# A graph kernel: the last table of sums cleared later and on another queue, and edges transposed two tiles at a time

### Which function is being tuned?

```python
h = relu(layernorm(x))
edge_in  = concat([h[col], edge_attr], axis=1)
flow_out = segment_sum(mlp2(edge_in, Wo1, bo1, Wo2, bo2) * (row < col), row)
flow_in  = segment_sum(mlp2(edge_in, Wi1, bi1, Wi2, bi2) * (row > col), row)
return x + mlp2(concat([flow_in, flow_out], axis=1), Wn1, bn1, Wn2, bn2)
```

### What does the change do?

Three things are changed together. The late clearing takes 15 pieces and not nine (the whole last table), is issued on SyncE's queue, one piece a group from group 3 on, and the first 64 scatters use three tables. Transposes take two neighbouring tiles of edges at once (128 columns of features, from the loaded tile itself), so a group has two and not four; the copy that doubled each tile is gone, VectorE writes the masked half of the transposed tile and ScalarE an unmasked copy into the other half, and the first layer uses the weights `Wo1` and `Wi1 - Wo1`. The row of directions is stored once and not twice.

```diff
-LATE = 9
+LATE = 15
+AT_FIRST = 3
+ALONE = 64
+CLEAR_FROM = 3
...
+def table_of(n):
+    return n % AT_FIRST if n < ALONE else (n - ALONE) % TABLES
...
-                for d, (scale, bias) in enumerate(((-1.0, 1.0), (1.0, 0.0))):
-                    act.activation(dirs[:, b, d, :].rearrange("q (t p) -> q p t", t=TILES),
-                                   out_r[:, b, :].rearrange("q (p t) -> q p t", t=TILES),
-                                   ACT.Copy, scale=scale, bias=bias).then_inc(dirs_made, 1)
+                act.activation(dirs[:, b, :].rearrange("q (t p) -> q t p", t=TILES),
+                               out_r[:, b, :].rearrange("q (p t) -> q t p", t=TILES),
+                               ACT.Copy, scale=-1.0, bias=1.0).then_inc(dirs_made, 1)
...
+                if CLEAR_FROM <= i < CLEAR_FROM + LATE:
+                    clear_tables(sp, keep["zeros"], late_pieces, late_zeroed, i - CLEAR_FROM, i - CLEAR_FROM + 1)
...
-                nc.vector.tensor_tensor(maskedT[:, n % 2, :], ps_t[:], dir_sb[:, n % 4, :],
-                                        ALU.mult).then_inc(maskedT_made, 1)
+                for odd in range(2):
+                    came = slice(odd * FEAT, (odd + 1) * FEAT)
+                    last = nc.vector.tensor_tensor(
+                        by_tile(maskedT[FEAT:P, n % 2, :], odd),
+                        ps_t[came, :].rearrange("f (u e) -> f u e", e=P),
+                        by_tile(dir_sb[came, n % 4, :], odd), ALU.mult)
+                last.then_inc(maskedT_made, 1)
...
-                    nc.tensor.matmul(ps_h[:], keep["w_edge"][:], maskedT[:, b % 2, :], start=True, stop=False)
+                    nc.tensor.matmul(ps_h[:], keep["w_split"][:], maskedT[:, b % 2, :], start=True, stop=False)
...
-                    for t in range(TILES):
+                    for u in range(2):
                         last = nc.tensor.transpose(
-                            ps_t[:, t * P:(t + 1) * P],
-                            paired[:, a % PAIREDS, t, :, :].rearrange("p d f -> p (d f)"), ident[:])
+                            ps_t[:, u * P:(u + 1) * P],
+                            edges_sb[:, a % 4, 2 * u:2 * u + 2, :].rearrange("p t f -> p (t f)"), ident[:])
...
-            def pair(n):
-                act.wait_ge(edges_in[n % 4], turns(n))
-                if n >= PAIREDS:
-                    act.wait_ge(transposed, n - PAIREDS + 1)
-                act.activation(paired[:, n % PAIREDS, :, :, :], edges_sb[:, n % 4, :, :].unsqueeze(2)
-                               .to_broadcast([P, TILES, 2, FEAT]), ACT.Copy).then_inc(paired_made, 1)
+            def plain(n):
+                act.wait_ge(transposed, n + 1)
+                act.wait_ge(maskedT_made, n + 1)
+                for odd in range(2):
+                    last = act.activation(by_tile(maskedT[0:FEAT, n % 2, :], odd),
+                                          ps_t[odd * FEAT:(odd + 1) * FEAT, :]
+                                          .rearrange("f (u e) -> f u e", e=P), ACT.Copy)
+                last.then_inc(plain_made, 1)
...
-            clear_tables(pool, keep["zeros"], late_pieces, late_zeroed, 0, LATE)
...
-                    turn, c = divmod(TILES * k + t, TABLES)
+                    c = table_of(TILES * k + t)
+                    turn = dealt(c, TILES * k + t)
+                    if c == AT_FIRST and not turn:
+                        for zeroed in late_zeroed:
+                            pool.wait_ge(zeroed, 16 * LATE // CLEARING)
```

More of the change, by code:

```diff
@@ L53 @@
 SAMES = 5
-PAIREDS = 2
 BOTHS = 3
@@ L246, in gnn_kernel @@
     row_keys = dram("row_keys", (sh.blocks * P, 2 * GROUP), U16)
-    dir_rows = dram("dir_rows", (sh.blocks * P, 2 * GROUP), U8)
+    dir_rows = dram("dir_rows", (sh.blocks * P, GROUP), U8)
     order_keys = dram("order_keys", (sh.sorted_blocks * P, GROUP))
@@ L267, in gnn_kernel @@
             "w_edge": sb("w_edge", [P, HID]),
+            "w_split": sb("w_split", [P, HID]),
             "w_second": sb("w_second", [P, 2 * FEAT]),
@@ L308, with dealt @@
 PIECES = 2 * STEP + 1
+def table_of(n):
+    return n % AT_FIRST if n < ALONE else (n - ALONE) % TABLES
+def dealt(c, n):
+    alone = len(range(c, min(n, ALONE), AT_FIRST)) if c < AT_FIRST else 0
+    return alone + len(range(ALONE + c, n, TABLES))
 def landed(c, n):
-    return 16 * ((n - 1 - c) // TABLES + 1) if n > c else 0
+    return 16 * dealt(c, n)
 def load_nodes(eng, sh, x, x_sb, loaded):
@@ L385, in prepare @@
         rows_u = dst_i[:].bitcast(U16).rearrange("q b (k e) -> q b k e", k=2)
-        dirs_from = sums.shape[1] - 2 * NB * GROUP // (4 * FEAT)
+        dirs_from = sums.shape[1] - NB * GROUP // (4 * FEAT)
         dirs = sums[:, dirs_from:, :].rearrange("p j f -> p (j f)").bitcast(U8).rearrange(
-            "p (b k e) -> p b k e", k=2, e=GROUP)
+            "p (b e) -> p b e", e=GROUP)
         assert dirs_from >= 82 + SORTED * TILES // FEAT
@@ L466, in prepare @@
         block = ctx.enter_context(nc.Block())
-        N_WEIGHTS = 14
+        N_WEIGHTS = 16
         N_CONST = 9
@@ L526, in _ @@
                                  rows_u.rearrange("q b k e -> q b (k e)")).then_inc(rows_stored, 16)
-                    sp.wait_ge(dirs_made, 2 * NB)
-                    sp.dma_start(dir_rows.rearrange("(b q) k -> q b k", q=P),
-                                 dirs.rearrange("q b k e -> q b (k e)")).then_inc(rows_stored, 16)
+                    sp.wait_ge(dirs_made, NB)
+                    sp.dma_start(dir_rows.rearrange("(b q) e -> q b e", q=P), dirs).then_inc(rows_stored, 16)
             clear_tables(sp, keep["zeros"], pieces, tables_zeroed, EARLY + PER_STEP * steps, len(pieces))
@@ L591, in _ @@
                 (keep["w_edge"][0:FEAT, :], Wi1[FEAT:2 * FEAT, :]), (keep["w_edge"][FEAT:P, :], Wo1[FEAT:2 * FEAT, :]),
+                (keep["w_split"][0:FEAT, :], Wo1[FEAT:2 * FEAT, :]), (keep["w_split"][FEAT:P, :], Wi1[FEAT:2 * FEAT, :]),
                 (keep["w_second"][:, 0:FEAT], Wi2), (keep["w_second"][:, FEAT:2 * FEAT], Wo2),
@@ L762, in split_biases @@
                 dve.wait_ge(weights_in, 16 * N_WEIGHTS)
+                nc.vector.tensor_tensor(keep["w_split"][FEAT:P, :], keep["w_split"][FEAT:P, :],
+                                        keep["w_edge"][FEAT:P, :], ALU.subtract)
                 nc.vector.tensor_copy(b_parts[:, 0, :], b_row[:]).then_inc(biases_split, 1)
@@ L925, in edge_phase @@
         col = sb("col", [P, 4, 2 * TILES])
-        paired = sb("paired", [P, PAIREDS, TILES, 2, FEAT])
         onehot = sb("onehot", [P, 2, GROUP], BF16)
@@ L951, in edge_phase @@
         found_all = sb("found_all", [1, 1])
-        ps_t = ps("ps_t", [P, 512])
+        ps_t = ps("ps_t", [P, 2 * P])
         ps_h = ps("ps_h", [P, 512])
@@ L966, in edge_phase @@
         col_made = sem("col_made")
-        paired_made = sem("paired_made")
+        plain_made = sem("plain_made")
         onehot_made = sem("onehot_made")
@@ L1015, in stash_turns, with by_tile @@
             return 16 * (n // 2 + 1), 16 * ((n + 1) // 2)
+        def by_tile(row, odd):
+            return row.rearrange("f (u o e) -> f u o e", u=2, e=P)[:, :, odd, :]
         @block.sync
@@ L1022, in _ @@
                 if i >= 4:
-                    sp.wait_ge(paired_made, i - 3)
+                    sp.wait_ge(transposed, i - 3)
                 sp.dma_start(edges_sb[:, r, :, :].rearrange("p t f -> p (t f)"),
@@ L1030, in _ @@
                     sp.wait_ge(maskedT_made, i - 3)
[L1031 to L1034, removed]
+                sp.dma_start(dir_sb[:, r, :], dir_rows[group:group + 1, :].to_broadcast([P, GROUP])
+                             ).then_inc(keys_in[r], 16)
                 if plan.is_sorted[i]:
@@ L1151, in _ @@
                 if front:
-                    dve.wait_ge(keys_in[r], 3 * turns(i))
+                    dve.wait_ge(keys_in[r], 2 * turns(i))
                     if plan.scatters(i):
@@ L1203, in _ @@
                         for c in range(TABLES):
-                            dve.wait_ge(added[c], landed(c, TILES * (k - FLOWS + 1)))
+                            if dealt(c, TILES * (k - FLOWS + 1)):
+                                dve.wait_ge(added[c], landed(c, TILES * (k - FLOWS + 1)))
                     nc.vector.tensor_scalar(slot_u[:, k % FLOWS, :], kept[:, k % 2, :], spare[:, 0:1], None,
@@ L1278, in _ @@
                     pe.wait_ge(maskedT_made, b + 1)
+                    pe.wait_ge(plain_made, b + 1)
                     if b >= 1:
                         pe.wait_ge(hidden_made, b)
-                    nc.tensor.matmul(ps_h[:], keep["w_edge"][:], maskedT[:, b % 2, :], start=True, stop=False)
+                    nc.tensor.matmul(ps_h[:], keep["w_split"][:], maskedT[:, b % 2, :], start=True, stop=False)
                     pe.wait_ge(window_in[b % 4], turns(b))
@@ L1286, in _ @@
                 if plan.at(a):
-                    pe.wait_ge(paired_made, a + 1)
+                    pe.wait_ge(edges_in[a % 4], turns(a))
```

(27 more changed lines are left out.)

### What did one profiled run look like?

How to read it: one execution, slowest core, us unless ns; L and a number is a source line. 1 busy time by engine, 2 the same in 40 slices (tenths; PEclk the granted TensorE clock), 3 DMA queues, 4 the chain that set the end, 5 groups by cost and what they waited for, 6 DMA issues and landing times. The chain is left out here.

```text
span 4754.5 us, 120189 instructions
## 1 busy us (share of the span) xinstructions
PE 4241.1 (89%) x35383; PEld 3563.0 (75%) x35383; DVE 3738.6 (79%) x14871; ACT 3025.4 (64%) x6323; POOL 3786.9 (80%) x2349
## 2 busy tenths in 40 slices
PE   4588889999999999999999999999999999999965
PEld 3366668887778888778887878887788788888753
DVE  7466678877788888888888878888888888888865
ACT  5688886666666666666666766666666665555222
POOL 5388888888888888888888888888888888888860
PEclk8799999999999999999999999999999999999987
DMA  7788787777677777777767777767777776667567
GB/s 276 251 149 149 147 161 137 132 134 130 122 145 134 135 131 128 142 133 134 133 131 136 137 128 137 135 123 147 133 129 135 129 141 117 119 114 122 78 132 253
DMA packets 1081823, 674.89 MB, mean 142 GB/s; under 512 B 732592, under 2 KB 960821, under 8 KB 1078844
## 3 DMA queue, kind: packets, MB, share of 16 engines
q1 hardware_dynamic: 622520, 540.92, 41.6%
q0 software_dynamic: 331296, 79.09, 26.2%
q10 hardware_dynamic: 127370, 47.16, 4.0%
HBM read 493.24 MB, written 173.48 MB: 140 GB/s over the span
## 5 line engine op out<-in xcount | busy, mean ns | idle before, releaser
L1421 POOL DMA_INDIRECT flow<-flow_sb,slot_u x2296 | 3696.0, 1610 | 740.2 <-issue 640.8
L1233 PE MATMUL ps_s<-tile_sb,hot 128*128 128x193 bf16 x14988 | 1510.1, 248 | 166.2 <-DVE hot L1119 109.2
L1233 PEld LDWEIGHTS ps_s<-tile_sb,hot 128*128 128x128 bf16 x14988 | 1287.3, 99 | 237.7 <-DVE hot L1119 173.9
L1119 DVE TENSOR_SCALAR hot<-count,offset 128x768 bf16<-128x768 uint16 (+5 forms) x3278 | 1089.2, 391 | 9.1 <-PE ps_s L1233 3.8
L1271 PE MATMUL ps_z<-w_second,hidden 128*128 128x128 f32 x6256 | 873.4, 283 | 98.2 <-ACT hidden L1362 97.6
L1271 PEld LDWEIGHTS ps_z<-w_second,hidden 128*128 128x128 f32 x6256 | 773.1, 194 | 126.5 <-ACT hidden L1362 124.5
L1281 PE MATMUL ps_h<-maskedT,w_edge 128*128 128x512 f32 x1564 | 831.8, 614 | 15.6 <-DVE maskedT L1127 15.1
L1127 DVE TENSOR_TENSOR maskedT<-ps_t,dir_sb 128x512 f32<-128x512 f32 x782 | 533.9, 683 | 356.0 <-PE ps_t L1291 347.8
L1362 ACT ACTIVATE hidden<-ps_h 128x512 f32<-128x512 f32 x782 | 460.3, 589 | 377.0 <-PE ps_h L1284 375.1
L1161 DVE SCALAR_TENSOR_TENSOR same<-keys_sb,col,tri 128x128 f32<-128x128 uint16 x2296 | 668.3, 344 | 13.1 <-DMA keys_sb<-row_keys 9.4
L1347 ACT ACTIVATE both<-ps_z 128x512 f32<-128x512 f32 x782 | 458.4, 586 | 343.3 <-PE ps_z L1271 336.1
(11 more groups left out here) (135 smaller groups left out, 3834.9 us busy)
## 6 DMA issues: line engine op xcount, KB each, us to landing
keys_sb<-row_keys SPq DMA_DIRECT2D x574, 256.0 KB
edges_sb<-in_edge_attr SPq DMA_DIRECT2D x782, 128.0 KB
order_sb<-order_keys SPq DMA_DIRECT2D x208, 256.0 KB
dir_sb<-dir_rows SPq DMA_DIRECT2D x1564, 32.0 KB
stash<-in_order ACTq DMA_DIRECT2D x208, 196.0 KB
tile_sb<-stash SPq DMA_DIRECT2D x104, 392.0 KB
flow<-flow_sb,slot_u POOLq DMA_INDIRECT x2296
keys_sb<-row_keys SPq DMA_DIRECT2D x208, 128.0 KB
```

What stands on the lines that cost most here:

```text
L1119: nc.vector.tensor_scalar(hot[:, u % HOT, needed], keep["count"][:, needed], offset[:, c % 2, at:at + 1], None, ALU.is_equal).then_inc(hot ...
L1233: last = nc.tensor.matmul(ps_s[:, q % 3, side * SPAN:(side + 1) * SPAN], hot[:, u % HOT, b * P:(b + 1) * P], tile_sb[:, unit["lot"] % FIN, ...
L1421: pool.indirect_dma_start(out=tables[c], out_offset=bass.IndirectOffsetOnAxis(ap=slot_u[:, k % FLOWS, t:t + 1], axis=0), in_=flow_sb[:, k ...
```

### What were the times without the change?

| | before |
|---|---|
| median of 3 runs | 4752.52 us |
| the profiled execution's own time | 4756.57 us |
| its span | 4754.5 us |
| TensorE matmul busy | 4241.1 us (89%) |
| VectorE busy | 3738.6 us (79%) |
| ScalarE busy | 3025.4 us (64%) |
| GpSimd busy | 3786.9 us (80%) |
| mean granted TensorE clock | 0.973 |

### What was expected?

The prediction took GpSimd's 2296 scatters to bound the edge phase, and summed 4752.5 - 20 (preparation) - 5 (first loads) - 4 (tail) + 7 (three tables) to about 4730 us, with 4706 to 4754 us 8 times in 10.

### Faster or slower?

New time over old: 1.0601, so slower.

The changed kernel takes 5036.55 us (median of 4 runs, 5032.76 to 5044.0) against 4751.93 us of the kernel before (4747.43 to 4755.73). The ratio is 1.0601, with a 95% interval of 1.0583 to 1.0620: 6% slower, 284.6 us.

What follows compares the result with a forecast made beforehand.

Steps and rivals of the forecast that it cites:

- ScalarE's and VectorE's part of the change: Edge phase: doubling copy swapped for half-height copies and VectorE's split product, claimed mostly not on the path; no time counted.
- a faster maker of messages waits for GpSimd: Edge phase: the ring of seven flows is full, so TensorE's 236 us of saved transposes mostly miss the path.
- The terms for the start: Before the first scatter: preparation ends earlier, -20 us, and the first loads run without nine clears, -5 us.
- The preparation: Before the edge phase: seven of 14 direction copies and the clears holding SyncE's queue for 10.57 us go, -20 us.
- From first load to first scatter: From 195 to 222 us: loads no longer share the DMA engines with nine clears, -5 us.
- The waits on three tables: First 64 scatters: each may start only when the third before has landed; a sixth landing late costs +7 us.
- The strongest way to slower: Early scatters: fifteen clears slow landings to 9 us, 73 us lost, near 4797 us; slower by over 0.2% given 0.11.
- the sum: Whole kernel: 4752.5 - 20 - 5 - 4 + 7, about 4730 us.
- the tail: Near the end, where TensorE sets the pace: about 15 groups each save some 0.3 us, -4 us.

### Why was the prediction wrong?

The prediction was 4730 us, faster than the 4751.93 us before; the kernel took 5036.55 us, 6% slower.

**The main cause.** In the changed kernel TensorE's first layer needs an unmasked copy that ScalarE makes from the transposed tile, after VectorE's product and behind all that ScalarE has queued for the group before: the flow copy, the copies of sorted rows, the signs. The transposes of the next group wait for the same copy, as they write the PSUM tile that it reads. So the loop from transpose over product, copy and first layer to the next transpose passes through ScalarE's queue once a group. TensorE stood idle ahead of the first layer for 469.8 us where it had been 15.6, and GpSimd, which bounded the kernel before, waited 478.5 us for flows where it had been 39.9. Two runs close the case from both sides. With copies of the same size kept at the same place but written to a tile that nobody reads, the changed kernel took 4724.41 us, 312 us less, with half of the first layer's sum left out. With only two waits added to the kernel before, which send TensorE's first layer through ScalarE's queue at that place, it took 5037.97 us: 279.8 us more between the first scatter and the last, where the change itself has 308.4. What the other 28.6 us are was not separated.

**The step that failed.** The prediction put ScalarE's and VectorE's part of the change off the path: GpSimd is the bound, a maker of messages waits for it, and ScalarE's doubling copy is only exchanged for two half-height copies of about the same price. The prices were somewhat off: 584.5 us of copies against 485.5, VectorE's product 661.6 against 533.9, and TensorE's transposes fell from 472.8 to 312.9 us and not to half. That didn't decide, as VectorE's and ScalarE's work was all still there in the run of 4724.41 us. What was missed is where the copy stands. The old one fed a transpose ahead of time, so its delays fell on nobody; the new one lies between transpose and first layer. It was counted as work, where it is a dependency. The premise, that a faster maker of messages waits for GpSimd, was true of the kernel before (VectorE waited 304.3 us for room in the ring of seven flows) but was used for makers of which one had got slower: the ring only protects as long as a group is made quicker than GpSimd scatters it.

**Why copy and product go one after the other.** In the diff the copy waits for the product, though its values come from the transpose alone. The Trainium skill, "PSUM — Partial Sum Buffer", section "PSUM bank collisions raise a hardware error", says that two engines may not access one PSUM bank in the same 32-partition quadrant at the same time, two readers included. Product and copy read the same PSUM tile, both in partitions 0 to 63 and then 64 to 127; no run here lets them overlap or staggers their halves. The trace does show the price of the order: 0.86 us of product and 0.75 us of copy stand in a row in the loop, where there was one product of 0.68 us. When the copy was moved ahead of ScalarE's flow copy, sorting copies and signs, with the product behind it, the kernel took 4905.45 us: 132 us of the loss went, 152 us stayed, with VectorE waiting 595.2 us at the product. How much of that 152 us is the serial pair and how much the relu that the moved copy stands behind was not separated.

**The steps that held.** The terms for the start were right and only somewhat small. The preparation was to end 20 us earlier, and the first edge load starts at 169.84 us and not 195.17, which is 25.3 us; with the clearing alone it starts at 189.39 us, so 5.8 us of that are the clearing's and 19.5 us came with the rest of the change, in which the seven direction copies left take about 1.1 us each and not 2.4. From first load to first scatter 5 us were to go: it is 22.0 us where it was 27.2. The waits on three tables were put at 7 us. Among the first 64 scatters GpSimd waited nine times for a landing, 10.5 us in all or 7.8 us beyond the gap of 0.30 us that stands ahead of nearly every scatter, and the 65th, which goes into the same table as the 64th, waited another 2.6 us. The strongest way to slower, landings so late that three tables lose 73 us, did not come: with the clearing alone the kernel took 4742.32 us, a ratio of 0.9978 (0.9968 to 0.9988). And where nobody waits for the copy, 4724.41 us stand beside the 4730 us of the sum, in which the price of the new dependency had no term. That the two are so close is in part luck: in that run the first scatter came 31.1 us earlier and not 25, and the stretch of the scatters got 6.9 us shorter where the sum has it 3 us longer. That the tail would win 4 us couldn't be seen in the changed kernel, as it is no longer bound there as before.

### What carries over to other kernels?

When an operation moves to another engine, ask first what it now stands between, and what that engine has queued ahead of it; compare its busy time only then. A copy that runs a group ahead may be late without harm, while one that stands in the loop between two matmuls of the same group makes every delay of its engine a delay of TensorE. An engine held back by a full buffer hides slower makers only up to its own pace, here 7.6 us for a scattered group (four scatters of 1.61 us and four gaps of 0.30). As 574 of the 782 groups are scattered, that is about 5.6 us a group on average; the loop of the changed kernel took 6.05 us (4731.2 us over 782 groups). Price the longest loop across engines against that before counting on the buffer.

### What did the runs show of the hardware?

ScalarE's direction copies (128 x 512 values, f32 to one byte) took 9.52 us for four when they wrote with a stride and read in a row. They took 2.25 us for two when they wrote in a row and read with a stride, as ScalarE's timeline of the changed kernel shows: 2.4 us against 1.1 us each. Whether the order of the writes or of the reads counts was not separated.

```profile
108.79 2.25 ACT L658 ACTIVATE sums<-out_r 128x512 uint8<-128x512 f32 x2
```
